# Scores ahead of the first turn, and other banks for VectorE, in the attention steps that build keys

## What was changed

In steps with a key unit and no value unit, the first half of the next scores is issued ahead of turn 0 instead of behind it, directly after the previous step's `multiply`. In these steps VectorE copies groups 4 and 6 instead of 0 and 4, and ScalarE copies group 0 instead of group 6. VectorE takes both first score halves before any copy, and its copy of group 6 stands between the two second halves. Steps with a value unit and the last chunk's steps stay as they were.

```diff
--- before.py
+++ after.py
@@ -154,10 +154,6 @@
     return m // QUAD - 1 if m >= QUAD and m % QUAD == 0 else None
 
 
-def emptied_by(u):
-    return "act" if u[0] == "V" or u[0] == "T" and u[2] not in (0, 4) else "dve"
-
-
 class Plan:
 
     def __init__(self, layer):
@@ -178,7 +174,21 @@
         self.counts = {e: [0] for e in ("act", "dve")}
         for u in self.units:
             for e in self.counts:
-                self.counts[e].append(self.counts[e][-1] + (emptied_by(u) == e))
+                self.counts[e].append(self.counts[e][-1] + (self.emptied_by(u) == e))
+
+    def scores_first(self, m):
+
+        return bool(self.keys_of(m)) or self.values_of(m) is not None
+
+    def dve_banks(self, m):
+
+        return (4, 6) if self.scores_first(m) and not self.values_of(m) else (0, 4)
+
+    def emptied_by(self, u):
+
+        if u[0] == "T":
+            return "dve" if u[2] in self.dve_banks(u[1]) else "act"
+        return "act" if u[0] == "V" else "dve"
 
     def values_of(self, m):
 
@@ -194,7 +204,7 @@
 
     def emptied(self, u):
 
-        return self.counts[emptied_by(u)][self.at[u] + 1]
+        return self.counts[self.emptied_by(u)][self.at[u] + 1]
 
 
 HELD = [(c, b) for c in range(NC) for b in range(KEPT["L2x"][c])]
@@ -931,7 +941,7 @@
 
                     if plan.at[u] >= RING:
                         v = plan.units[plan.at[u] - RING]
-                        pe.wait_ge(s[f"t_{emptied_by(v)}"], plan.emptied(v))
+                        pe.wait_ge(s[f"t_{plan.emptied_by(v)}"], plan.emptied(v))
 
                 def key_unit(c, hf, nb):
 
@@ -1000,10 +1010,11 @@
                         pe.wait_ge(s["o_taken"], m // QUAD)
                     pe.wait_ge(s["t_dve"], plan.emptied(("T", m, 4)))
                     pe.wait_ge(s["t_act"], plan.emptied(("T", m, TURNS - 2)))
+                    last_bank = s[f"t_{plan.emptied_by(('T', m, TURNS - 1))}"]
                     at = m % QUAD * P
                     for n in range(TB // 2):
                         if TB + 2 * n + 1 >= 4 * (TURNS - 1) and TB + 2 * n - 1 < 4 * (TURNS - 1):
-                            pe.wait_ge(s["t_act"], plan.emptied(("T", m, TURNS - 1)))
+                            pe.wait_ge(last_bank, plan.emptied(("T", m, TURNS - 1)))
                         for g in range(4):
                             i, b = g // 2, 2 * n + g % 2
                             t = i * TB + b
@@ -1035,11 +1046,12 @@
                         key_unit(0, 1, nb)
 
                 for m in range(PAIRS):
-                    if plan.values_of(m):
+                    if plan.scores_first(m):
                         scores(m + 1, 0)
                         turn(m, 0)
                         turn(m, 1)
-                        value_unit(*plan.values_of(m)[1:])
+                        if plan.values_of(m):
+                            value_unit(*plan.values_of(m)[1:])
                     else:
                         turn(m, 0)
                         if m + 1 < PAIRS:
@@ -1476,6 +1488,8 @@
                     soften(n)
 
                 for m in range(PAIRS):
+                    if 0 not in plan.dve_banks(m):
+                        take_turned(m, 0)
                     take_turned(m, 1)
                     if not plan.values_of(m):
                         take_turned(m, 2)
@@ -1485,7 +1499,8 @@
                         value_unit(*plan.values_of(m)[1:])
                         take_turned(m, 2)
                     for g in (3, 5, 6):
-                        take_turned(m, g)
+                        if g not in plan.dve_banks(m):
+                            take_turned(m, g)
                     if m + 1 < PAIRS:
                         soften(2 * m + 2)
                     if plan.keys_of(m):
@@ -2013,6 +2028,9 @@
                         take_scores(2 * m + 2, 0)
                         take_turned(m, 0)
                         take_scores(2 * m + 3, 0)
+                    elif plan.scores_first(m):
+                        for n in range(2):
+                            take_scores(2 * m + 2 + n, 0)
                     else:
                         take_turned(m, 0)
                         if m + 1 < PAIRS:
@@ -2021,6 +2039,8 @@
                     take_turned(m, 4)
                     if m + 1 < PAIRS:
                         take_scores(2 * m + 2, 1)
+                    if 6 in plan.dve_banks(m):
+                        take_turned(m, 6)
                     if quad_turned(m) is not None:
                         take_quad(quad_turned(m))
                     if m + 1 < PAIRS:
```

## What the kernel has to compute

```python
def _L2_xattn_ref(Q, K, V, mask, Wq, bq, Wk, bk, Wv, bv, Wo, bo):
    q = _split_heads(Q @ Wq.T + bq)
    k = _split_heads(K @ Wk.T + bk)
    v = _split_heads(V @ Wv.T + bv)
    scores = jnp.einsum('bhqd,bhkd->bhqk', q, k) * scale
    scores = jnp.where(mask == 0, -jnp.inf, scores)
    attn = jax.nn.softmax(scores, axis=-1)
    out = jnp.einsum('bhqk,bhkd->bhqd', attn, v)
    ...
    return out @ Wo.T + bo
```

## Baseline

| | before |
|---|---|
| median of 3 runs | 1495.17 us |
| the profiled execution's own time | 1493.25 us |
| its span | 1491.4 us |
| TensorE busy (matmul) | 1421.2 us, 95% |
| VectorE busy | 946.8 us, 63% |
| ScalarE busy | 935.1 us, 63% |
| chain that ended last, TensorE's share | 83% |
| granted TensorE clock | 0.995 of full speed |

### Its profile

How to read it: one execution, slowest core, us unless ns; L and a number is a source line. 1 busy time by engine, 2 the same in 40 slices (tenths; PEclk the granted TensorE clock), 3 DMA queues, 4 the chain that set the end, 5 groups by cost and what they waited for, 6 DMA issues and landing times.

```text
span 1491.4 us, 34099 instructions
## 1 busy us (share of the span) xinstructions
PE 1421.2 (95%) x14088; PEld 1079.0 (72%) x14088; DVE 946.8 (63%) x1783; ACT 935.1 (63%) x1411; POOL 86.6 (6%) x36
## 2 busy tenths in 40 slices
PE   6899998899999999999988999999999999999889
PEld 5798987667777767777666976777777777777644
DVE  5622394577777777777875136866767776768632
ACT  3211242368887888788882127878788887878711
POOL 0000000110101010101000011010101010100000
PEclk9999999999999999999999999999999999999989
DMA  9966975484434355345405657343434343423346
GB/s 393 374 239 245 339 245 221 174 295 147 163 125 164 125 199 183 139 160 178 150 8 199 254 186 252 125 150 125 149 125 149 125 149 125 149 100 122 152 200 260
DMA packets 59481, 274.43 MB, mean 184 GB/s; under 512 B 7104, under 2 KB 7360, under 8 KB 52544
## 3 DMA queue, kind: packets, MB, share of 16 engines
q1 hardware_dynamic: 59328, 272.25, 49.7%
HBM read 163.04 MB, written 6.42 MB: 114 GB/s over the span
## 4 chain that ended last, share of the span: by engine, by line
PE 83%; DVE 6%; ACT 4%; issue 4%; DMA 2%; POOL 0%; SPq 0%; POOLq 0%; DVEq 0%
PE T L984 16%; PE O L1010 10%; PE S L970 9%; PE S L759 8%; PE O L984 8%; PE T L942 7%; PE T L955 4%; PE O L942 3%; PE O L1364 3%; PE O L759 2%; PE O L955 2%; PE S L1085 2%; PE O L1156 2%; ACT sc L1456 1%; DMA ctx_in<-in_ctx_cols 1%
## 5 line engine op out<-in xcount | busy, mean ns | idle before, releaser
L1456 ACT ACTIVATE sc<-sc,small 128x1792 f32<-128x1792 f32 x168 | 300.2, 1787 | 2.7 <-DVE small L1937 1.0
L1442 ACT ACTIVATE pT<-T 128x512 f32<-128x512 f32 x373 | 216.5, 598 | 77.4 <-PE T L984 75.5
L984 PE MATMUL T<-consts,sc 128*128 128x128 f32 x1578 | 234.1, 280 | 9.5 <-ACT sc L1456 8.9
L1937 DVE CUSTOM_DVE_ANT_0 sc<-S,arena,small 128x896 f32<-128x896 f32 x192 | 216.4, 1149 | 25.9 <-PE S L970 25.4
L984 PEld LDWEIGHTS T<-consts,sc 128*128 128x128 f32 x1578 | 172.4, 141 | 64.3 <-issue 37.7
L1010 PEld LDWEIGHTS O<-pT,arena 128*32 128x32 f32 x6272 | 164.4, 110 | 65.9 <-issue 64.9
L1010 PE MATMUL O<-pT,arena 128*32 128x128 f32 x6272 | 194.4, 274 | 0.6 <-ACT pT L1442 0.6
L1937 DVE CUSTOM_DVE_ANT_0 sc<-S,mask_bias,small 128x896 f32<-128x896 f32 x144 | 162.6, 1149 | 19.2 <-PE S L970 18.7
L970 PE MATMUL S<-keys,q 64*128 64x512 f32 (+1 forms) x896 | 151.2, 414 | 3.2 <-DVE small L1937 2.7
L1910 DVE COPY pT<-T 128x512 f32<-128x512 f32 x152 | 104.7, 689 | 56.1 <-PE T L984 55.4
L1442 ACT ACTIVATE pT<-O 128x512 f32<-128x512 f32 x187 | 112.0, 599 | 39.6 <-PE O L984 38.2
(11 more groups left out here) (406 smaller groups left out, 1865.1 us busy)
## 6 DMA issues: line engine op xcount, KB each, us to landing
keys<-keys_hl SPq DMA_DIRECT2D x224, 448.0 KB, 4.4
ctx_in<-in_ctx_cols SPq DMA_DIRECT2D x46, 896.0 KB, 5.8
wide<-in_ctx_rows SPq DMA_DIRECT2D x14, 896.0 KB, 4.9
wide<-in_up_L0f SPq DMA_DIRECT2D x8, 1408.0 KB, 7.4
sc<-in_ctx_cols SPq DMA_DIRECT2D x10, 896.0 KB, 6.3
wide<-in_up_L2f SPq DMA_DIRECT2D x8, 1024.0 KB, 6.9
wide<-in_down_L2f SPq DMA_DIRECT2D x8, 1024.0 KB, 4.8
wide<-in_up_L3f SPq DMA_DIRECT2D x4, 2048.0 KB, 8.5
```

Source lines behind the costliest of these rows:

```text
L984: last = nc.tensor.transpose(ring(plan, u)[:, t * P:(t + 1) * P], weights_of(2 * m + i)[:, b * P:(b + 1) * P], ident)
L1442: nc.scalar.activation(pT2[:, g * BANK:(g + 1) * BANK], ring(plan, u), ACT.Copy).then_inc(s["t_act"], 1)
L1456: nc.scalar.activation(weights_of(n), weights_of(n), ACT.Exp, bias=n_best[c % 2][:, h:h + 1], scale=-1.0, accum_out=l_new[c % 2][:, h:h + ...
L1937: V.tensor_tensor_reduce(weights_of(n)[:, i * HC:(i + 1) * HC], S4f[:, n % 2 * 2 * BANK:n % 2 * 2 * BANK + HC], mask_of(c)[:, i * HC:(i + ...
```

## On the chip

The edit hardly moved the run time (+0.27%).

| | before | after |
|---|---|---|
| median (20 runs each) | 1492.01 us | 1498.32 us |
| lowest to highest | 1489.02 to 1497.67 us | 1492.98 to 1503.5 us |
| span of the profiled execution | 1491.4 us | 1496.5 us |
| granted TensorE clock | 0.995 | 0.993 |

The kernel before was timed again with the changed one, 20 runs each. The change made it slower by about a quarter of a per cent: the ratio of the new time to the old is 1.0027, with a 95% interval of 1.0015 to 1.0039, that is about 4.0 us on 1492.01 (2.2 to 5.8). The two medians lie further apart, 6.3 us; single runs of one kernel spread over 9 to 11 us, so this text goes by the ratio. The predicted time was 1499.0 us.

A forecast was written before the change was run, and what follows sets the result against it. TensorE sets the pace in the two long attention layers, with ScalarE close behind. The terms, 7.5 - 1.4 - 2.7 = 3.4 us or a little more lost, led to a forecast of 1499.0 us, between 1489 and 1505 us.

The forecast's parts named there:

- The loss in slow steps: In 34 changed steps whose predecessor turned no quad, ScalarE's late copy of bank 0 loses 0.22 us each: 7.5 us.
- The switch saved: In the other 12 changed steps, scores ahead of the first turn save one switch: about 0.12 us each, 1.4 us.
- The five waits: In five L2x steps the second scores no longer wait for VectorE, which takes scores before any copy: 2.7 us gained.
- The way to the other side: ScalarE's copies keep up, all 46 changed steps gain 0.12 us, five waits for VectorE go: kernel takes 1487 us.

## Looking back

### Why the prediction was right

The main cause, shown: the copy of bank 0, the PSUM bank that turn 0 fills, went to ScalarE, where it stands in program order behind the second exponential; turn 3 reuses bank 0, so TensorE waits for that copy. This is the wait that the prediction named. In a step of the changed kernel the copy began at 363.94, as the exponential of 1.78 us let go, and turn 3 came at 364.66, after 0.21 us of waiting. This happens in the slow steps, that is the changed steps whose predecessor turned no quad: there ScalarE comes out of its exponential latest (it starts 0.14 us ahead of the scores, behind a quad 0.58 us), and a step takes 8.22 us in L2x where it took 8.01. With the new banks but the old order, the same steps took 8.22 us too, so there the order is not the cause. With the new order alone, bank 0 staying on VectorE but behind a score half, they took 8.42 us: the loss follows the late copy of bank 0. With the key copy that stands between ScalarE's two exponentials given to VectorE ahead of 32 of the 34 slow steps (all but each layer's first), and the rest as in the changed kernel, they fell to 7.88 us, and the kernel went from a ratio of 1.0027 to one of 0.9944 against the kernel before.

The Trainium skill (PSUM — Partial Sum Buffer, section Engine vs sequencer instructions) states that "ScalarE/VectorE/GpSimdE queues are strict FIFO". The traces agree: the copy never ran ahead of the exponential, though by the trace its data had been complete for 0.36 us (363.58 to 363.94).

Point by point:

- **The loss in slow steps.** The prediction took 34 steps at 0.22 us, 7.5 us in all, from the end of the exponential and the spacing of the copies. Measured on the 32 steps that have a `multiply` before them: 4.4 us in 21 steps of L2x (0.21 each) and 1.7 us in 11 steps of L3x (0.15 each), 6.1 us; the first steps of the two layers lost 0.30 and 0.33 us, which makes 6.8 us in all. The mechanism and the size in L2x were right. L3x was mis-sized because the step read for it was one of L2x: in L3x the key copy ahead of the exponential has no bias and takes 0.53 us instead of 0.62 (means of 56), the exponential starts 0.09 us earlier, and the plain slow steps (no quad, no chunk's end) lose 0.12 us and not 0.21. That small difference in ScalarE's lead, passed on whole to the step, supports the cause. One step of L3x lost 0.41 us; why it lost more is not shown.
- **The switch saved.** The prediction took 0.12 us from the 12 quick steps for one switch less between scores and turning. Measured: 0.10 us in each of the seven quick steps (those behind a quad) that do not also follow a summing (7.97 to 7.87). With only the banks changed they stayed at 7.97, so this gain comes only with the new order.
- **The five waits.** The prediction gave back 2.7 us in the five steps of L2x that follow VectorE's summing of a chunk, where the second scores had waited for VectorE. Together with the switch they gained 3.0 us, 0.60 each (8.60 to 8.01). With only the banks changed they gained 0.55 (8.60 to 8.05): it is enough that VectorE no longer copies group 0 ahead of the scores.
- **The sum.** The prediction came to 7.5 - 1.4 - 2.7 = 3.4 us. The steps show 3.1 us: 6.8 lost, 3.0 gained in the five steps and 0.7 in the other seven quick ones. The loss and the gains were each taken a little too high, and part of that cancels. The runs show 4.0 us (2.2 to 5.8), and the profiled spans differ by 5.1 us. The 2.0 us by which the spans differ outside the steps lie in stretches whose work the change doesn't touch: 1.5 us less ahead of the first exponential of L2x, 0.9 us more between the two layers, 2.7 us more behind the last `multiply` of L3x. In the last two the granted clock fell lower: to 0.50 (1.2 GHz) for about 3 us between the layers, where it stayed at 1.00 in the profile before, and to a mean of 0.92 against 0.94 at the end. Between the layers TensorE had stood idle twice just before (1.15 and 0.52 us), in the profile before as well, and eight matmuls then took 3.57 us instead of 1.89. The same 0.9 us stand there in both other kernels with the new banks, and not in the one with the order alone; whether the new banks bring it about is not shown.
- **The time.** That 1499.0 lies so near the measured 1498.32 us is in part luck: it was worked out from 1495.17 us, the median of three runs, and over 20 runs the kernel before took 1492.01. The prediction gave its best chance, 0.43, to a kernel slower by over 0.3%, and 0.38 to one within 0.3%; the measured 0.27% is within, with an interval that reaches over the line.
- **The way to the other side.** The prediction named a kernel of 1487 us if ScalarE kept up. A kernel in which it does was made, by giving VectorE the key copy, and took 1486.2 us, where the kernel before took 1495.24 on the same chip. So the condition was named rightly, and the forecast hung on its not being met.

### What to carry to other kernels

Before handing a copy to an engine with spare time on average, look at what that engine does at the moment when the buffer must come free: ScalarE was busy for 63% of the span, but held by an exponential just then. In this ring of three banks the copies and the turns that wait for them follow each other about 0.48 us apart, so the late first copy put off the whole row behind it; such a copy belongs on an engine that is free there. When steps repeat exactly, compare their lengths kind by kind: losses and gains of 0.1 us stand out to 0.01 us, where the run times spread over several us.

### What the runs showed of the hardware that was not expected

ScalarE's copy of 128x448 from PSUM took 0.62 us in L2x, where it adds a bias from a per-partition operand, and 0.53 in L3x, where it is a plain copy; the cost of the change in a plain slow step differed between the layers by the same 0.09 us. In three kernels turn 3 started 0.14 us after the copy it waited for had ended (364.52 to 364.66, 334.81 to 334.95, and from VectorE 334.13 to 334.27): the hand-over of a bank had the same price from either engine. ScalarE's copies, 0.58 to 0.61 us each, begin 0.48 us apart, so behind a late first copy, with the next turns done, they follow in a tight row (363.94, then two in 1.08 us from 364.42).
